# RWKV-7 layer of an eight-stage network: transposing T by blocks on the vector engine, clearing tiles on GpSimd, and one block for the norm and the first front

## What was changed

There are three parts.

1. At levels 1 to 4 the transpose of T is no longer grown by products of its own. The vector engine makes it from the updated T with one transposition of 32 x 32 blocks, and X is computed only in the columns that are used. At level 0 the scores go straight into the transpose by a predicated copy over an identity, and T is its block transposition; the product with the identity on the tensor engine goes. Level 5 stays as it was.
2. The nine memsets of RWKV move from the end of the norm on the vector engine to the start of the norm on GpSimd.
3. The norm and the first front are one block, with no barrier between them; each engine waits for the weights' loads, and the vector engine for the first normalised tile.

```diff
+TURNED = range(1, B_LEVELS - 1)
...
         def lt_times_t(pe, l):
             pe.wait_ge(n.lt_ready, l + 1)
-            if l > 0:
-                pe.wait_ge(n.t_ready, max(2 * l, 3))
+            pe.wait_ge(n.t_ready, max(2 * l, 3))
             for at in range(MATS):
                 for b in corners:
-                    rhs = block_ident[b] if l == 0 else t[b, at, 0]
-                    last = nc.tensor.matmul(ps_x[b, at], lt[b, l, at], rhs, start=True, stop=True)
+                    if l in TURNED:
+                        last = nc.tensor.matmul(ps_x[b, at, 0:HALF // 2], lt[b, l, at], own_half(t[b, at, 0], 1 << l, 0),
+                                                start=True, stop=True)
+                    else:
+                        last = nc.tensor.matmul(ps_x[b, at], lt[b, l, at], t[b, at, 0], start=True, stop=True)
...
         def t_times_x(pe, l):
...
             for at in range(MATS):
                 for b in corners:
-                    nc.tensor.matmul(ps_dt[b, at, 0], t[b, at, 1], own_half(x_sb[b, at], h, 0), start=True, stop=True)
-                for b in corners:
-                    last = nc.tensor.matmul(ps_dt[b, at, 1], x_sb[b, at], own_half(t[b, at, 1], h, 1), start=True,
-                                            stop=True)
+                    last = nc.tensor.matmul(ps_dt[b, at, 0], t[b, at, 1], x_sb[b, at, 0:HALF // 2], start=True, stop=True)
+                if l not in TURNED:
+                    for b in corners:
+                        last = nc.tensor.matmul(ps_dt[b, at, 1], x_sb[b, at], own_half(t[b, at, 1], 1 << l, 1), start=True,
+                                                stop=True)
...
         def core_pe(pe, front):
             values_pe(pe)
-            lt_times_t(pe, 0)
             bonus_pe(pe)
...
             def masks(l):
...
                 dve.wait_ge(n.sc_ready, l + 1)
-                nc.vector.tensor_tensor(second(lt[:, l]), part(0, 0), keep.to_broadcast([P, MATS, nb, h]), ALU.mult
-                                        ).then_inc(n.lt_ready, 1)
+                if l == 0:
+                    dve.wait_ge(n.t_clear, 1)
+                    nc.vector.copy_predicated(second(t[:, :, 1]), bits.to_broadcast([P, MATS, nb, h]), part(0, 0)
+                                              ).then_inc(n.lt_ready, 1)
+                else:
+                    nc.vector.tensor_tensor(second(lt[:, l]), part(0, 0), keep.to_broadcast([P, MATS, nb, h]), ALU.mult
+                                            ).then_inc(n.lt_ready, 1)
...
             def update(l):
                 for r in range(2):
...
-                    nc.vector.tensor_tensor(own, grown, own, ALU.add).then_inc(n.t_ready, 1)
+                    if r == 1 and l in TURNED:
+                        dve.wait_ge(n.t_ready, 2 * l + 2)
+                        nc.vector.transpose(t[:, :, 1], t[:, :, 0]).then_inc(n.t_ready, 1)
+                    else:
+                        nc.vector.tensor_tensor(own, grown, own, ALU.add).then_inc(n.t_ready, 1)
...
+            nc.vector.tensor_copy(t[:, :, 1], ident).then_inc(n.t_clear, 1)
             dve.wait_ge(n.diag_ready, 1)
...
             masks(0)
             dve.wait_ge(n.lt_ready, 1)
-            nc.vector.tensor_tensor(t[:, :, 1], lt[:, 0], ident, ALU.add).then_inc(n.t_ready, 1)
-            dve.wait_ge(n.x_ready, 1)
-            nc.vector.tensor_tensor(t[:, :, 0], ps_x, ident, ALU.add).then_inc(n.t_ready, 2)
+            nc.vector.transpose(t[:, :, 0], t[:, :, 1]).then_inc(n.t_ready, 3)
             masks(1)
...
             @block.gpsimd
             def _(pool):
+                for x in todo:
+                    nc.gpsimd.memset(x, 0.0).then_inc(m.clr, 1)
                 ln_pool(nc, g, ln, pool)
+                pool.wait_ge(m.clr, len(todo))
+                pool.wait_ge(m.w_in, 16 * LOADS)
+                front_pool(pool, Chain(pool, n.g_step))
...
             @block.vector
             def _(dve):
                 ln_dve(nc, g, ln, dve)
-                todo = [lt[:], bq_b[:], bq[:], kaq_b[:], kaq[:], uf[:], *(x[:] for x in cols_s), xn_all[:, :, TOKENS:]]
-                for x in todo:
-                    nc.vector.memset(x, 0.0).then_inc(m.clr, 1)
-                dve.wait_ge(m.clr, len(todo))
-        s.barrier()
-
-        with nc.Block() as block:
...
+                dve.wait_ge(m.w_in, 16 * LOADS)
+                dve.wait_ge(ln.xn_ready, 1)
                 front = front_dve(dve, 0, True)
```

More of the change, by code:

```diff
@@ L2619, in rwkv7 @@
         n = s.names("g_clear first_scaled rows_scaled cols_scaled g_step colg_ready final_ready diag_ready diag_done sc_ready "
-                    "lt_ready sc_done x_ready x_in_sb dt_ready t_ready corner_in_sb cross_in_sb uf_ready bg_ready bg_in_sb "
+                    "lt_ready sc_done x_ready x_in_sb dt_ready t_ready t_clear corner_in_sb cross_in_sb uf_ready bg_ready bg_in_sb "
                     "e0_ready e0_in_sb d0_ready d0_in_sb z_ready z_in_sb e1_ready e1_in_sb d1_ready d1_in_sb y_ready")
@@ L2781, in lt_times_t @@
             pe.wait_ge(n.lt_ready, l + 1)
-            if l > 0:
-                pe.wait_ge(n.t_ready, max(2 * l, 3))
+            pe.wait_ge(n.t_ready, max(2 * l, 3))
             for at in range(MATS):
                 for b in corners:
-                    rhs = block_ident[b] if l == 0 else t[b, at, 0]
-                    last = nc.tensor.matmul(ps_x[b, at], lt[b, l, at], rhs, start=True, stop=True)
+                    if l in TURNED:
[3 more added lines that the diff above has]
+                        last = nc.tensor.matmul(ps_x[b, at], lt[b, l, at], t[b, at, 0], start=True, stop=True)
             last.then_inc(n.x_ready, 1)
         def t_times_x(pe, l):
-            h = 1 << l
             pe.wait_ge(n.x_in_sb, l)
@@ L2965, in core_act @@
             for l in range(1, B_LEVELS):
-                act.wait_ge(n.x_ready, l + 1)
-                nc.scalar.activation(x_sb[:], ps_x, ACT.Copy).then_inc(n.x_in_sb, 1)
+                act.wait_ge(n.x_ready, l)
+                wide = HALF // 2 if l in TURNED else HALF
+                nc.scalar.activation(x_sb[:, :, 0:wide], ps_x[:, :, 0:wide], ACT.Copy).then_inc(n.x_in_sb, 1)
             act.wait_ge(n.sc_done, B_LEVELS)
@@ L2971, in core_act @@
             front.loras()
-            act.wait_ge(n.x_ready, LEVELS)
+            act.wait_ge(n.x_ready, B_LEVELS)
             nc.scalar.activation(x_sb[upper], ps_x[upper], ACT.Copy).then_inc(n.x_in_sb, 1)
@@ L3194, in core_pool @@
             pool.wait_ge(n.sc_ready, LEVELS)
+        todo = [lt[:], bq_b[:], bq[:], kaq_b[:], kaq[:], uf[:], *(x[:] for x in cols_s), xn_all[:, :, TOKENS:]]
         with nc.Block() as block:
@@ L3205, in _ @@
                 sp.dma_start(block_mask[:].rearrange("p l n -> p (l n)"), a.block_mask).then_inc(m.w_in, 16)
-                sp.wait_ge(m.w_in, 16 * LOADS)
             @block.gpsimd
             def _(pool):
+                for x in todo:
+                    nc.gpsimd.memset(x, 0.0).then_inc(m.clr, 1)
                 ln_pool(nc, g, ln, pool)
+                pool.wait_ge(m.clr, len(todo))
+                pool.wait_ge(m.w_in, 16 * LOADS)
+                front_pool(pool, Chain(pool, n.g_step))
             @block.tensor
@@ L3214, in _ @@
                 ln_pe(nc, g, ln, pe)
[L3216 to L3222, removed]
-                todo = [lt[:], bq_b[:], bq[:], kaq_b[:], kaq[:], uf[:], *(x[:] for x in cols_s), xn_all[:, :, TOKENS:]]
-                for x in todo:
-                    nc.vector.memset(x, 0.0).then_inc(m.clr, 1)
-                dve.wait_ge(m.clr, len(todo))
-        s.barrier()
-        with nc.Block() as block:
[L3230 to L3235, removed]
+                pe.wait_ge(m.w_in, 16 * LOADS)
                 front = front_pe(pe, True)
@@ L3248, in _ @@
             def _(act):
+                ln_act(nc, g, ln, act)
+                act.wait_ge(m.w_in, 16 * LOADS)
                 front = front_act(act, True)
@@ L3264, in _ @@
             def _(dve):
+                ln_dve(nc, g, ln, dve)
+                dve.wait_ge(m.w_in, 16 * LOADS)
+                dve.wait_ge(ln.xn_ready, 1)
                 front = front_dve(dve, 0, True)
```

## What the kernel has to compute

```python
x = x + _L0_attn_a_ref(_layernorm(x, axis=-1), ...)

def rwkv7_op(r, w, k, v, a, b):          # heads of 64 channels
    def step(S, inp):
        rt, wt, kt, vt, at, bt = inp
        sa = jnp.einsum('bhij,bhj->bhi', S, at)
        S = S * wt[:, :, None, :] + sa[:, :, :, None] * bt[:, :, None, :] + vt[:, :, :, None] * kt[:, :, None, :]
        yt = jnp.einsum('bhij,bhj->bhi', S, rt)
        return (S, yt)
    _, y = jax.lax.scan(step, S0, (rs, ws, ks, vs, as_, bs))
```

## The kernel as it stood

| | |
|---|---|
| median of 3 runs | 5987.8 us (5983.49 to 5988.79) |
| profiled execution, device time | 5970.65 us |
| profiled execution, span | 5968.9 us |
| granted tensor-engine clock, whole span | 0.941 |
| norm and memsets of RWKV | 10.0 to 43.9 us |
| first front | 45.3 to 69.9 us |
| core of batch entry 0, from its first matmul to that of entry 1 | 71.3 to 140.3 us |
| busy share, PE / DVE / ACT / POOL, whole span | 88 / 56 / 46 / 37% |

### One profiled run, no edit

One profiled execution on the slowest core, in us unless ns is written; L12 is line 12 of the kernel. 1 busy time (PEld: TensorE's weight loads), 2 busy tenths in 40 slices (PEclk: granted clock), 3 DMA queues, 4 the chain that ended last, 5 costly groups with the idle time before them and its releaser, 6 DMA issues. The chain is left out here.

```text
span 5968.9 us, 121667 instructions
## 1 busy us (share of the span) xinstructions
PE 5242.4 (88%) x51404; PEld 3459.5 (58%) x51404; DVE 3357.1 (56%) x4620; ACT 2749.9 (46%) x5090; POOL 2221.9 (37%) x1391
## 2 busy tenths in 40 slices
PE   6888699855899589999999999997999988889999
PEld 5777466543566267666676666764444355554444
DVE  5555445434444288888888888885222166662221
ACT  3222444444444366666666666664111166771111
POOL 4555100001000077777777777774222200002222
PEclk8999799977899799999999999999999988899999
DMA  0000000000000000000000000001111100011111
GB/s 28 3 2 2 31 1 1 17 0 31 1 1 1 17 26 18 24 19 25 19 18 24 19 25 19 18 26 76 47 39 39 38 1 0 0 75 47 39 39 46
DMA packets 60895, 134.76 MB, mean 23 GB/s; under 512 B 12055, under 2 KB 25623, under 8 KB 59131
## 3 DMA queue, kind: packets, MB, share of 16 engines
q1 hardware_dynamic: 60410, 127.73, 6.5%
HBM read 125.20 MB, written 2.50 MB: 21 GB/s over the span
## 5 line engine op out<-in xcount | busy, mean ns | idle before, releaser
L607 PE MATMUL ps<-moe_xn_all,moe_w 128*128 128x512 f32 x1792 | 806.1, 593 | 3.3 <-DVE moe_h L720 3.3
L720 DVE TENSOR_TENSOR moe_h<-moe_silu,ps 128x512 f32<-128x512 f32 x224 | 153.9, 688 | 935.2 <-ACT moe_silu L662 928.2
L662 ACT ACTIVATE moe_silu<-ps 128x512 f32<-128x512 f32 x224 | 133.8, 597 | 985.5 <-PE ps L607 985.4
L1819 DVE SCALAR_TENSOR_TENSOR kda_cv<-kda_pre,kda_w_front,kda_cv 128x1024 f32<-128x1024 f32 x298 | 584.7, 1963 | 4.2 <-ACT kda_cv L1739 1.7
L607 PEld LDWEIGHTS ps<-moe_xn_all,moe_w 128*128 128x128 f32 x1792 | 339.1, 190 | 425.1 <-issue 420.0
L563 POOL TENSOR_TENSOR moe_h<-moe_h,moe_cb 128x512 f32<-128x512 f32 x176 | 233.6, 1327 | 696.4 <-DVE moe_h L720 696.4
L2022 POOL TENSOR_TENSOR kda_g<-kda_g,kda_f 128x512 f32<-128x512 f32 x225 | 474.6, 2109 | 15.1
L617 PE MATMUL ps<-moe_h,moe_w 128*128 128x512 f32 x896 | 420.4, 592 | 0.0
L1701 PE MATMUL ps<-kda_xn_all,kda_w_front 128*128 128x512 f32 x808 | 372.7, 605 | 27.4 <-DMA kda_w_front<-in_Kw 25.1
L2051 POOL TENSOR_TENSOR kda_cols<-kda_col,kda_g 128x512 f32<-128x512 f32 x192 | 371.4, 1934 | 17.0 <-POOL kda_f L2028 1.7
L2117 PE MATMUL ps<-kda_x_sb,kda_t 64*64 64x32 f32 x5120 | 310.1, 220 | 41.1 <-ACT kda_x_sb L2195 41.1
(11 more groups left out here) (503 smaller groups left out, 12064.1 us busy)
## 6 DMA issues: line engine op xcount, KB each, us to landing
kda_col<-kda_beta SPq DMA_DIRECT2D x34, 512.0 KB, 4.1
moe_w<-in_Mw SPq DMA_DIRECT2D x6, 2816.0 KB, 20.0
moe_cb<-kda_beta SPq DMA_DIRECT2D x64, 256.0 KB, 3.1
kda_w_front<-in_Kw SPq DMA_DIRECT2D x34, 455.0 KB, 4.3
moe_cb<-kda_beta SPq DMA_DIRECT2D x32, 224.0 KB, 2.9
kda_w_out<-in_Kw SPq DMA_DIRECT2D x32, 192.5 KB, 2.4
moe_cb<-kda_beta SPq DMA_DIRECT2D x32, 192.0 KB, 2.8
moe_cb<-kda_beta SPq DMA_DIRECT2D x32, 160.0 KB, 2.6
```

Source lines behind the costliest of these rows:

```text
L607: last = nc.tensor.matmul(ps_gu[u % 2][r], w13[:, k, i, r], n.xn[:, k, cols(c)], start=k == 0, stop=k == KD - 1)
L1819: ins = nc.vector.scalar_tensor_tensor(cv[i % 2][:], pre[i % 2][:, :, j:j + SEQ], w_vec(w, K_CONV + i * CONV + j), cv[i % 2][:], ALU.mult, ...
```

## Timing with the edit

Run time stayed within half a per cent, down by 0.33%.

| | before | after |
|---|---|---|
| median of 8 runs | 5986.06 us (5975.46 to 5990.52) | 5966.22 us (5957.72 to 5972.10) |
| ratio, 95% interval | | 0.9967 (0.9956 to 0.9978) |
| profiled execution: span | 5968.9 us | 5962.0 us |
| first matmul of the first core | 71.28 us | 60.38 us |
| first load of the stage after RWKV | 628.78 us | 606.95 us |

What follows compares the result with a forecast made beforehand. A chain crossing engines was taken to set the end in both touched stretches. The front's 13 us and the rounds' 28 us (3.5 us in each of eight) sum to 41 us: 5947 us, range 5930 to 5965.

Steps and rivals of the forecast that it cites:

- The direction and the place: Whole kernel: faster by over 0.2% at chance 0.93, with all of the gain in the first 650 us of the span.
- The front: Before the first front: it starts when the vector engine's norm ends at 32.12 us, not at 45.26 us; 13 us gone.
- The memsets: Start of the norm: clearing 11,264 elements takes GpSimd an estimated 11.7 us, in idle time from 10 to 22.59 us, costing nothing.
- The rounds: Core rounds: shorter products and the dropped identity product, less transposition cost and engine limits, give 3.5 us per round, 28 us in eight.
- 1.0 us in each of levels 1 to 4: Levels 1 to 4: half of the second set of products goes, about 1.0 us less per level on the chain to the sum.
- the forecast of 0.35 us: Levels 1 to 4, vector engine: transposition at 0.73 us replaces half of two additions' 0.76 us, 0.35 us more per level.
- 3 to 4 us ahead of them: Last level: GpSimd has its columns at 168.80 us, only 3 to 4 us before needed, and cannot follow a larger gain.
- the forecast had 1.15 us for that: Core round: the product with the identity, 1.15 us, leaves the tensor engine.

## Looking back

### Why the prediction was half right

**The main cause of the outcome.** The products that grew the transpose of T, half of those behind the scores, left the tensor engine at four levels of each round, 1.0 us a level. But the step that follows them, the vector engine's sum, came only 0.35 us sooner behind the start of these products: it was now held by the vector engine's own queue. The tensor engine then waited more and was granted less clock, and the products and scores ahead of that stretch took 0.38 us longer. So levels 1 to 5 gained nothing (26.96 us before, 27.40 us after), and what the rounds gained came from elsewhere.

**The direction and the place were right.** Faster was forecast, and the whole gain lies in the first stage: run alone, it went from 640.0 to 618.2 us, and the full kernel from 5986.1 to 5966.2 us. The size was not: 41 us were forecast, 19.8 us came, and 5966.2 us lies just above the range that ended at 5965 us.

**The front: 13 us forecast, 10.9 us came.** The step "the front starts when the norm ends" was right; the front indeed opened 13.6 us earlier. What it left out is that the front's own first part gets longer when it overlaps. The first of the vector engine's twelve mixes (the inputs of the projections) met GpSimd's last scaling of the norm, took 2.44 us and ended 0.28 us behind that scaling; the other eleven took 0.47 us each (0.48 us before), and all twelve 6.80 us instead of 4.84 us. And the table load for tanh (1.28 us), which had stood at the opening of the block and was hidden in a wait, now stood behind that wait and was not. The Trainium skill ("ScalarE activation tables: per-element evaluation and per-set limits", section "Table sets in the compiler and the runtime") says that the loads are placed per block; the two traces agree with it, with the load at 45.27 us at the opening of its own block before, and at 39.18 us behind the wait after the blocks were joined. With the joined block and the moved memsets alone the first stage, run alone, took 633.8 us instead of 640.0 us by the medians, and 10.6 us less by the quickest executions; in the traces the first core started 11.1 us sooner. Why the median keeps only 6.2 us of that isn't shown.

**The memsets were right.** They were to fit into GpSimd's idle time, at an estimated 11.7 us. It made them in 9.8 us, between 9.82 and 19.61 us, before the norm called it at 22.22 us.

**The rounds: 3.5 us each forecast, 1.4 us came in the full kernel (10.9 us in eight), and this is the step that failed.** It took the products that leave the tensor engine, 1.0 us in each of levels 1 to 4, as time that leaves the level, less 0.35 us for the transposition, up to the limits of the other engines. The length of the products did shrink, from about 2.0 to 1.1 us. Yet the stretch from the scores to the sum gave 1.4 us per round, the X products and scores of the same levels took 1.5 us back, and level 5, which was not changed, grew by 0.36 us. Four things stood in place of the gain:

- The sum that opens the next level stands in the vector engine's queue behind four mask operations, 1.3 us, which can't begin before the scores end. With products of about 2.0 us behind the scores the masks were hidden; with 1.1 us they are the longer arm. How much could count stood in the trace of before: there the vector engine, done with the masks, waited 12.7 us in all for the products ahead of the 32 sums of levels 1 to 4, 0.4 us a level. In the trace after it waits 2.8 us, and the stretch to the sum shrank by 0.35 us. With three of the four mask operations moved behind the sum, level 1 fell from 5.0 to 3.9 us.
- The vector engine is nearly full: with the stage run alone it was busy 30.1 of the 33.4 us from the first diagonal copy to the end of the levels (28.7 of 34.3 us before), with 0.5 us more per level for sum and transposition (1.18 us from sum to mixes, where the two sums had taken 0.67 us; the forecast of 0.35 us left out that the transposition waits for the sum to have been written). With the mixes cut to 16 of 256 columns, 5.1 us of work less per round, levels 1 to 5 shortened by 1.4 us, in the kernel before so cut only by 0.5 us.
- The tensor engine, with less to do and longer to wait (37.7 us for the sums instead of 24.7 us), was granted less clock: 0.88 in the rounds instead of 0.92. Levels in which X product and scores together took over 2.6 us were 15 of 32 instead of 6 in the full traces, and X product and scores took 2.56 us a level instead of 2.18 us, though their count was the same. With the removed products put back, unused, and the stage run alone, the clock of the rounds went back from 0.88 to 0.91 and this stretch from 2.39 to 2.19 us.
- GpSimd makes the columns of the last scores. The prediction had it 3 to 4 us ahead of them and took 3.5 us per round as what it could follow. That was read from one round (3.5 us, the largest of the eight); the mean of the eight was 2.3 us, so at GpSimd's pace in that trace the last scores could start only 2.3 us sooner, even without the other three limits. In the changed kernel they start 1.0 us sooner, and 1.2 us of the margin are left.

These limits lie close together: that is the main finding. With the stage run alone at 618.2 us, lifting one of them moved the time little. Mixes of 16 columns brought it to 613.4 us; three mask operations behind the sum to 620.4 us; GpSimd's last columns 3.6 us sooner to 615.7 us, within the scatter of a few us. With both edits of the vector engine at once levels 1 to 4 fell from 5.04 to 4.29 us each, and the stage still took 617.1 us: in five of the eight rounds the last scores then waited for GpSimd's last columns, 9.9 us in all, and in four of these they ran at a granted clock of about 0.5. That all three edits together would have brought the forecast gain is not shown.

**Where the rounds' 10.9 us did come from.** By the medians with the stage run alone it was 15.5 us, so the amount is uncertain; what follows is from the two full traces. Level 0: the product with the identity and the two operations around it went, and the first product of level 1 starts 1.07 us sooner after the diagonal copies; the forecast had 1.15 us for that, so this term was about right. Another 0.55 us per round came behind the levels, where the tensor engine makes the front's first products and then e0; why was not isolated; the small rest is spread over the round. With the removed products put back but unused, the stage alone took 628.8 us instead of 618.2 us, so their removal was worth 10.6 us, not the 30 us that 32 levels at 1.0 us would be. This is what the removal saved with the costs of the change, such as the transpositions, left in place. What the clock alone costs was not measured: no run held it.

### What to carry to other kernels

When work is taken from one arm of a ring of engines, look at what stands beside it in the other engine's queue: the gain of a level ends where the next arm (here, masks ahead of the sum) becomes the longest, and it can be read beforehand from the other engine's wait ahead of that step (here 0.4 us a level, where 1.0 us was removed). Read such a margin in all rounds, not in one: GpSimd's was 1.7 to 3.5 us. Waits of the tensor engine are not neutral: the work behind them may run at half the clock, so a relief that turns into waiting can be partly paid back. When two stretches are joined to save a barrier, check what had been hidden in the first wait of the second one, a table load above all, and what now runs beside its first operations.

### What the runs showed of the hardware that had not been expected

- A mix of the vector engine, which reads two tiles in SBUF, is not slowed in proportion when it meets a GpSimd operation: it is held until that operation has ended. In the changed kernel's first front the first mix of 256 columns took 2.44 us and ended 0.28 us behind GpSimd's scaling, and the eleven with GpSimd done took 0.47 us each. In the rounds, cut to 16 columns, 66 of 96 mixes took 0.30 us on average and 30 took 0.68 to 1.32 us, each ending 0.03 us behind a GpSimd operation. The Trainium skill ("SBUF — State Buffer", section "SBUF: two separate sides") describes a port pair that the vector engine and GpSimd share as an exclusive lock: between a vector operation with two inputs in SBUF and a GpSimd operation that reads SBUF, the one that starts first has it for the whole instruction, and the other blocks. The traces agree with it by these ends.
- The tensor engine's scores took 2.05 us in a level where the granted clock was 0.50, behind a wait of 1.75 us, and 1.16 us in one where it was 1.00, behind a wait of 0.78 us. Taking an eighth of its instructions in the rounds away (9568 to 8288 records) went with a granted clock of 0.88 instead of 0.92, and its busy time fell only from 487.3 to 466.3 us.
